# The end of a block without GpSimd's drain, in a kernel of convolution and routed experts

## What was changed

The block is opened with `no_gpsimd_drain=True`. The engines still meet on semaphores where the block ends, but GpSimd's queue is not given the drain of its DMA queue there. Nothing inside the block is touched: the waits of SyncE on the last stores stay.

```diff
-        block = ctx.enter_context(nc.Block())
+        block = ctx.enter_context(nc.Block(no_gpsimd_drain=True))
```

## The program it belongs to

```python
x = x + relu(conv3x3(layernorm(x, 1e-6), kernel, groups=8) + bias)
t = x.reshape(-1, 128)                       # 4096 tokens
n = layernorm(t, 1e-5)
vals, idx = top_k(n @ router_w.T, 2)         # two of 8 experts for a token
w = softmax(vals)
y = sum(w[:, k] * expert(idx[:, k], n) for k in (0, 1))
# expert(e, n) = (silu(n @ w_gate[e]) * (n @ w_up[e])) @ w_down[e], hidden width 256
out = t + y
```

## The kernel as it stood

| what | value |
|---|---|
| times of three runs | 239.91, 230.6, 231.58 us (median 231.58) |
| the profiled execution's own time | 230.85 us |
| span of the profile | 229.1 us, 4691 instructions |
| mean granted TensorE clock | 0.954 |
| busy share | PE 82%, PEld 69%, DVE 53%, ACT 49%, POOL 55% |
| GpSimd's DMA queue | 4064 packets, 8.60 MB |
| indirect DMAs of GpSimd | 32 to `zsa`, 38 to `zsb` and 38 to `out`; means of 996, 972 and 971 ns |

### One profiled run, no edit

How to read it: one execution, slowest core, us unless ns; L and a number is a source line. 1 busy time by engine, 2 the same in 40 slices (tenths; PEclk the granted TensorE clock), 3 DMA queues, 4 the chain that set the end, 5 groups by cost and what they waited for, 6 DMA issues and landing times.

```text
span 229.1 us, 4691 instructions
## 1 busy us (share of the span) xinstructions
PE 187.6 (82%) x1268; PEld 157.6 (69%) x1268; DVE 120.9 (53%) x492; ACT 112.0 (49%) x252; POOL 125.7 (55%) x143
## 2 busy tenths in 40 slices
PE   7999998889876895887999998999819989999400
PEld 7576997878764664675877777988519768778400
DVE  6575794677684772643445444555224545444400
ACT  2696785767313431453654455666224546554200
POOL 6412458788768566354655654443745546556630
PEclk9999999999999997999999999999958999999955
DMA  6999601111124433154357345331234344311100
GB/s 229 292 393 385 217 4 48 48 40 49 37 63 121 109 108 108 46 152 145 97 178 208 104 153 154 103 118 52 67 108 119 98 140 112 101 46 46 34 25 0
DMA packets 22408, 26.69 MB, mean 116 GB/s; under 512 B 4064, under 2 KB 16996, under 8 KB 22384
## 3 DMA queue, kind: packets, MB, share of 16 engines
q1 hardware_dynamic: 18032, 17.72, 26.7%
q0 software_dynamic: 4064, 8.60, 10.8%
q10 hardware_dynamic: 288, 0.07, 0.1%
HBM read 16.16 MB, written 11.41 MB: 120 GB/s over the span
## 4 chain that ended last, share of the span: by engine, by line
PE 65%; DVE 9%; issue 8%; another core or an unknown queue 6%; ACT 4%; POOL 2%; POOLq 1%; ACTq 0%
PE ps_y L458 14%; PE ps_gu L440 8%; PE ps_h L448 8%; PE ps_gu L430 8%; PE ps_gu L435 7%; PE ps_gu L359 7%; PE ps_z L419 3%; PE ps_y L318 2%; POOL out L1057 2%; PE ps_gu L332 2%; ACT pad L556 1%; DVE bn L705 1%; DVE top_id L725 1%; PE ps_y L384 1%
## 5 line engine op out<-in xcount | busy, mean ns | idle before, releaser
L1044 POOL DMA_INDIRECT zsb<-zt x38 | 36.9, 972 | 32.4 <-DVE zt L910 15.9
L1057 POOL DMA_INDIRECT out<-zt x38 | 36.9, 971 | 27.9 <-DVE zt L910 14.2
L595 ACT ACTIVATE sg<-ps_gu,zt 128x256 f32<-128x256 f32 x76 | 35.8, 474 | 33.0 <-PE ps_gu L440 17.7
L902 DVE TENSOR_TENSOR hh<-ps_gu,sg 128x512 f32<-128x512 f32 x38 | 26.3, 691 | 45.2 <-issue 24.2
L458 PEld LDWEIGHTS ps_y<-wall,hT 128*128 128x128 f32 x304 | 40.0, 197 | 13.9 <-issue 11.8
L458 PE MATMUL ps_y<-wall,hT 128*128 x304 | 42.7, 285 | 7.3 <-issue 4.0
L430 PE MATMUL ps_gu<-wall,z_hi 128*128 x76 | 34.9, 459 | 7.2 <-ACT z_hi L589 6.4
L1035 POOL DMA_INDIRECT zsa<-zr x32 | 31.9, 996 | 13.5 <-issue 8.2
L910 DVE SCALAR_TENSOR_TENSOR zt<-ps_y,zt 128x128 f32<-128x128 f32 x76 | 23.1, 347 | 24.0 <-PE ps_y L458 13.2
L359 PE MATMUL ps_gu<-pad,ckw 128*128 128x128 f32 x256 | 31.4, 275 | 0.8 <-DVE pad L672 0.5
L359 PEld LDWEIGHTS ps_gu<-pad,ckw 128*128 128x128 f32 x256 | 29.9, 191 | 2.4 <-issue 1.2
(11 more groups left out here) (158 smaller groups left out, 227.7 us busy)
## 6 DMA issues: line engine op xcount, KB each, us to landing
zt<-zsb SPq DMA_DIRECT2D x38, 131.0 KB
zt<-zsa SPq DMA_DIRECT2D x38, 67.0 KB
xt<-x_rows SPq DMA_DIRECT2D x8, 256.0 KB, 8.3
ew<-gate_up_w SPq DMA_DIRECT2D x8, 256.0 KB, 7.9
xp<-x_pairs SPq DMA_DIRECT2D x8, 256.0 KB, 8.9
zsb<-nulls SPq DMA_DIRECT2D x8, 131.0 KB, 7.5
ckw<-conv_k SPq DMA_DIRECT2D x2, 512.0 KB, 6.8
wall<-down_w SPq DMA_DIRECT2D x1, 1024.0 KB, 12.4
```

What stands on the lines that cost most here:

```text
L595: nc.scalar.activation(sg[u % 2][:, s, :], ps_gu[u % 2][:, s * N:s * N + H], ACT.Silu, scale=zt[:, u % RING, s, RSTD:RSTD + 1]).then_inc(s ...
L902: nc.vector.tensor_tensor(hh[u % 2][:], ps_gu[u % 2].rearrange("p (s c) -> p s c", s=2)[:, :, H:2 * H], sg[u % 2][:], ALU.mult).then_inc(h ...
L1044: nc.gpsimd.indirect_dma_start(zsb, bass.IndirectOffsetOnAxis(row[:, SLOT_B:SLOT_B + 1].bitcast(U32), 0), row, None, bounds_check=last_row ...
L1057: nc.gpsimd.indirect_dma_start(out, bass.IndirectOffsetOnAxis(row[:, TOKEN:TOKEN + 1].bitcast(U32), 0), row[:, ACC:ACC + P], None, bounds_ ...
```

## On the chip

Faster: a run takes 2.3% less time than it did.

The changed kernel took 227.36 us (median of 10 runs, 225.13 to 229.27). The kernel before, run beside it, took 234.47 us (median of 10 runs, 230.6 to 239.91; the first three of these are the times given above). The medians differ by 7.1 us, a ratio of 227.36 / 234.47 = 0.970. Over the runs within 1.5% of the fastest of their kernel the ratio is 0.9765, with a 95% interval of 0.9699 to 0.983; as the times spread without a gap, this keeps only the lowest four of the ten runs before and nine of the ten after, and the gain comes out smaller, at about 5.5 us.

A forecast was written before the change was run, and what follows sets the result against it. GpSimd's drain was taken to bound the end; removing it cuts 7.5 us (228.9 - 221.4) from 230.85 us profiled and 231.58 us median, making 223.4 and 224.1 us. Forecast 223.6 us, range 221.8 to 226.5 us.

The forecast's parts named there:

- The saving of 7.5 us: At the block's end: without GpSimd's drain the end moves from 228.9 us to SyncE's arrival at 221.4 us.
- The fear that the work reappears after the block: After the block: whatever ends the program does the drain's work, time stays about 231 us; chance within 2% was 0.14.

The follow-up runs named there:

- the other set of runs: The kernel before and the changed kernel, neither edited, measured again side by side: medians 230.62 us and 223.22 us, ratio 0.9696.

## Looking back

### Why the prediction was right about the end and wrong about the time

- **The main cause of the gain, said in advance and confirmed.** The kernel became faster because the engines no longer wait at the block's end for GpSimd's drain. The prediction held that this drain of 12.07 us is the last thing on the path, that SyncE, which has seen the last store land, stands 7.6 us for it, and that without it the engines meet as soon as SyncE arrives. With the change, SyncE waits 0.2 us there, in two profiles. The saving of 7.5 us read from the trace came out as 7.1 us between the medians of one set of runs (234.47 to 227.36 us) and 7.4 us in another (230.62 to 223.22 us).
- **The fear that the work reappears after the block.** It was named as the strongest way to no gain, with about 231 us. It didn't: the executions take about 1.7 us more than their spans both before (230.85 against 229.1 us) and after (229.23 against 227.5 us).
- **The step that failed: the level from which the saving was taken off.** The prediction started from the profiled execution of 230.85 us and from the median of three runs, 231.58 us, which makes a base of about 231.1 us under its 223.6 us, and said that what comes ahead of the block's end keeps its times. The program there stays the same, but its time isn't one number: with ten runs the median of the kernel before was 234.47 us. So the base was about 3.4 us too low, and that is nearly all of the miss: 234.47 - 7.5 = 227.0 us, where 227.36 us were measured and the range ended at 226.5 us. In the other set of runs, where the kernel before had a median of 230.62 us, the same sum gives 223.1 us, and 223.22 us were measured. Both kernels were some 4 us faster in that set (3.9 and 4.1 us); why the level moved from set to set isn't known.
- **How well the saving is known.** That it agrees with the medians to within half a us is closer than the runs can show, and in part luck. The intervals of the ratios reach from 0.9699 to 0.983 in the first set and from 0.962 to 0.9772 in the second, which is a saving of 4 to 7 us of 234.47 us and of 5 to 9 us of 230.62 us. What the traces show directly is the wait at the end: 7.6 us in both profiles with the drain left as it was, 0.2 us in both without it.
- **The range was too narrow for what the three times showed.** They ran from 230.6 to 239.91 us, 9 us apart. A range of 4.7 us around a value built on the profiled execution and the median took the high one for an accident. The changed kernel, profiled twice, reached its end at 227.2 and at 220.8 us; the unchanged kernel at 221.4 and at 218.8 us. The first of these differences, 6.4 us, is nearly as large as the effect itself.
- **Is there a price ahead of the end?** The first profile of the changed kernel, 5.8 us later at its end than that of the kernel before, looks like one. But 5.0 of these 5.8 us had arisen by 103 us, over 120 us ahead of the only thing that was edited, and the second profile, at 220.8 us, lies between those of the unchanged kernel. A price of up to 2 us can't be excluded by the second set of runs, nor one of up to 3.5 us by the first (7.5 us less the smallest savings above). What made single executions longer was not isolated.
- **What the drain does.** The prediction left open what the drain's 8.9 us after the last indirect DMA are (219.96 to 228.9 us). Told to wait first for its stores to land, GpSimd still took 8.885 us for the drain; it is work, and not a wait for data. Cut in two, with a second drain after 70 of the 108 indirect DMAs, it took 5.78 us there and 3.2 us at the end.

The instruction that GpSimd shows as its last busy one ends before its data is in place. The Trainium skill, in "Perfetto Trace Analysis", section on the DMA instruction of SWDGE (GpSimd), says that the profiler's end of such an instruction is the end of descriptor generation, and not of the movement of the data. The trace agrees: the last one ended at 219.96 us, and SyncE's wait for its landing was over at 221.2 us, as the last start in this line of the kernel before shows (duration ns min/median/max, first and last start us):

```profile
L312 SPq EVENT_SEMAPHORE  x4: 17/28/28, 212.7 to 221.2; - x4
```

That gap, with SyncE's way from there to the block's end at 221.4 us, is why the saving is 7.5 us and not the whole 8.9 us: SyncE's wait for the stores remains as the next last thing.

### What to carry to other kernels

Look at the block's end in the queue's rows: where GpSimd has issued many indirect DMAs, its drain can be the last thing on the path, and the queue that already waits for every store on a semaphore shows the possible saving as its own wait there. Leave the drain out only if some queue in the block does wait for all those stores, as SyncE does here for the last eight units, and for the earlier ones by way of the ring; no run here left those waits out. In the one run with a second drain in the middle of the work, 5.78 us of the price only moved there, and the time didn't fall. A forecast is a difference plus a level: here the trace gave the difference (7.5 us, against 7.1 and 7.4 us between medians), but the level needs more than three runs, and a range no narrower than their spread.

### What the runs showed of the hardware

GpSimd's drain costs time by the number of indirect DMAs issued since the last one, even when all of them have landed: 8.885 us for 108 (82 ns each), 5.782 us for 70 (83 ns each) and about 3.2 us for 38 (84 ns each). Each of these DMAs is handed 128 rows, so the runs don't tell whether it goes by the DMAs or by their rows. It doesn't go by what they moved: in the kernel before GpSimd's DMA queue moved 2,848 packets (6.50 MB) for the first 70, up to 158.5 us, and 1,216 packets (2.10 MB) for the last 38, by which 8.885 us would split into 6.2 and 2.7 us (by bytes 6.7 and 2.2 us), and not into 5.78 and 3.2 us. The drain's shown start also misleads: in the kernel before it begins at 216.8 us, while two indirect DMAs of the same engine start later, at 218.99 us and here:

```profile
217.71 0.97 POOL L1057 DMA_INDIRECT out<-zt  x1 [0.30 <-issue]
```

So its 12.07 us overlap with them; only the 8.9 us after the last one are the drain's own.

The Trainium skill, in "DMA: Bandwidth & Descriptors", section on the anatomy of one DMA on the SWDGE path, puts the fixed part of such a DMA, setup and completion, at about 2.0 us. The trace agrees for the landing: the last one started at 218.99 us, and SyncE's wait for it was over at 221.2 us. The drain's 8.9 us are four times that, so they aren't that wait, as the 8.885 us of a drain that began after the landing show directly.
